# An expert layer in steps of 256 rows instead of 128, with the first layer's weights stationary in TensorE

### What is the reference?

```python
# x: 4 x 1024 x 256 (4096 tokens), E = 16 experts, TOP_K = 4, w1: 16 x 512 x 256, w2: 16 x 256 x 256
x = x + layernorm(attention(layernorm(x)))
t = xf * rsqrt(mean(xf * xf) + EPS) * norm_w
vals, idx = top_k(t @ gate_w.T + gate_b, TOP_K)
gates_k = softmax(vals); G[token, idx] = gates_k
h = einsum('mh,eoh->emo', t, w1) + b1
a = minimum(h[..., ::2], LIMIT)
b = clip(h[..., 1::2], -LIMIT, LIMIT)
act = a * sigmoid(ALPHA * a) * (b + 1.0)          # ALPHA = 1.702, LIMIT = 7
y = einsum('emi,edi->emd', act, w2) + b2
x = x + layernorm(x + einsum('me,emd->md', G, y))
```

### Which lines change?

A step takes 256 rows of one expert, so there are 80 steps; the padding behind each region grows to 256 rows. In the first layer the weights become the stationary operand and the transposed rows the moving one, so its result lies with features on partitions: it needs no second transposition, and the bias becomes one value per partition, which ScalarE and VectorE add while they read PSUM. The bias matmul goes; a table of bias columns for all steps is made once, by a one-hot matmul ahead of the loop. One gelu function (x times sigmoid of 1.702 x), with its result capped, takes the place of clip, sigmoid and one product. The weight address registers are loaded four at a time. The copy of the transposed rows moves from ScalarE to VectorE. Cut to its core (removed functions stand above):

```diff
-    REGION = N + P
+    T = 2 * P
+    REGION = N + T
     RING = 8
-    STEPS = -(-(N * TOP // P + E - 1) // RING) * RING
+    LOADS = 4
+    STEPS = -(-(N * TOP // T + E - 1) // RING) * RING
     ROUNDS = STEPS // RING
-    FIRST, TURN, SECOND = 1, 3, 4
-    SCALE = SECOND + 1
+    FIRST, SECOND, SCALE = 1, 2, 3
+    GELU_MAX = LIMIT / (1.0 + math.exp(-ALPHA * LIMIT))
     ROW = D + 2
     TOKEN, GATE = D, D + 1
     W1PART = C * O
     W2PART = C * D
-    PICK = 2 * (W1PART + W2PART)
-    WE = PICK + P
+    WE = 2 * (W1PART + W2PART)
...
+        bias_cols = wqk[:].rearrange("p w c d -> p (w c d)")[:, 0:O // P * STEPS].rearrange(
+            "p (n s) -> p n s", n=O // P)
...
+        tiles, utp, g_t, b_t, act_t, act_hl = views([RING * 2 * ROW] + 5 * [4 * D])
+        tiles = tiles.rearrange("p (c r n) -> p c r n", c=RING, r=2)
+        utp, act_hl = (v.bitcast(F16).rearrange("p (r n) -> p r n", r=2) for v in (utp, act_hl))
+        g_t, b_t, act_t = (v.rearrange("p (r n) -> p r n", r=2) for v in (g_t, b_t, act_t))
...
-                sp.dma_start(rows[bass.ds(at, P), :], zero_rows[:]).then_inc(pads_written, 16)
+                sp.dma_start(rows[bass.ds(at, T), :].rearrange("(r p) w -> p r w", p=P),
+                             zero_rows[:, :].unsqueeze(1).to_broadcast([P, 2, ROW])).then_inc(pads_written, 16)
...
-                wait(sp, result_sent[c], 16 * m)
-                sp.dma_start(tiles[:, c, :], rows[bass.ds(at, P), :]).then_inc(tile_loaded[c], 16)
...
+                back, before = divmod(c - 2, RING)
+                wait(pool, result_sent[before], 32 * (m + back + 1))
+                for r in range(2):
+                    pool.wait_ge(y_ready, 2 * (m * RING + c) + r + 1)
+                    apart(pool)
+                    pool.indirect_dma_start(
+                        sums[c % 2], bass.IndirectOffsetOnAxis(ap=tiles[:, c, r, TOKEN:TOKEN + 1].bitcast(U32), axis=0),
+                        y_t[:, c % 2, r * D:(r + 1) * D], None, bounds_check=last_token, oob_is_err=False,
+                        compute_op=ALU.add).then_inc(result_sent[c], 16)
...
+            def bias_out():
+                act.wait_ge(bias_cols_done, 1)
+                copy(bias_cols, bank[6][:, 0:O // P * STEPS].rearrange("p (n s) -> p n s", n=O // P)).then_inc(
+                    bias_cols_ready, 1)
+            def scale_result(m, q, c):
+                act.wait_ge(y_done, q + 1)
+                back, before = divmod(c - 2, RING)
+                wait(act, result_sent[before], 32 * (m + back + 1))
+                for r in range(2):
+                    act.activation(y_t[:, c % 2, r * D:(r + 1) * D], bank[6 + c % 2][:, r * D:(r + 1) * D], ACT.Copy,
+                                   scale=tiles[:, c, r, GATE:GATE + 1]).then_inc(y_ready, 1)
+            def high(q, c):
+                act.wait_ge(act_ready, q + 1)
+                wait(act, y_done, q - 1)
+                act.activation(act_hl[:, c % 2, 0:2 * D], act_t[:, c % 2, :], ACT.Copy,
+                               scale=A_SCALE / H_SCALE).then_inc(high_ready, 1)
+            def gelu(q, c):
+                act.wait_ge(ha_done, q + 1)
+                wait(act, act_ready, q - 1)
+                for h in range(C):
+                    at = slice(h * T, (h + 1) * T)
+                    last = act.activation(g_t[:, c % 2, at], bank[2 + c % 2][:, at], ACT.Gelu_apprx_sigmoid,
+                                          bias=bias_cols[:, h, bass.ds(q, 1)], scale=1.0 / H_SCALE)
+                last.then_inc(gelu_done, 1)
             def step(m, c):
...
+                q = m * RING + c
+                if live(q - SCALE):
+                    back, of = divmod(c - SCALE, RING)
+                    scale_result(m + back, q - SCALE, of)
+                if live(q - SECOND):
+                    high(q - SECOND, c - SECOND)
+                if live(q - FIRST):
+                    gelu(q - FIRST, c - FIRST)
+            bias_out()
+            act.activation(square_out[0:1, 0, 0:1], square_out[0:1, 1, 0:1], ACT.Gelu_apprx_sigmoid)
...
+            pe.wait_ge(w_low, 3 * E)
+            pe.wait_ge(experts_ready, 1)
+            pe.matmul(bank[4][0:E, 0:STEPS], ones[0:1, 0:E], step_bf[:, :], start=True,
+                      stop=True).then_inc(experts_spread, 1)
+            pe.wait_ge(onehot_ready, 1)
+            for n in range(O // P):
+                last = pe.matmul(bank[6][:, n * STEPS:(n + 1) * STEPS], b1_split[:, n * P:(n + 1) * P],
+                                 step_onehot[:, :], start=True, stop=True)
+            last.then_inc(bias_cols_done, 1)
             pe.wait_ge(tables_ready, 1)
...
+            pe.wait_ge(bias_cols_ready, 1)
+            def turn_rows(m, q, c):
+                pe.wait_ge(tile_loaded[c], 16 * m + 16)
+                wait(pe, u_copied, q - 1)
                 to = bank[c % 2][:, :].bitcast(F16)
-                for k in range(4):
-                    last = pe.transpose(to[:, k * P:(k + 1) * P], of[:, k * P:(k + 1) * P], ident16[:, :])
+                for r in range(2):
+                    of = tiles[:, c, r, 0:D].bitcast(F16)
+                    for k in range(4):
+                        last = pe.transpose(to[:, k * T + r * P:k * T + (r + 1) * P], of[:, k * P:(k + 1) * P],
+                                            ident16[:, :])
                 last.then_inc(u_turned, 1)
...
+            def first(to, c, half):
+                at = start_of(c)
+                for f in range(C):
+                    n = 0
+                    for h in range(C):
+                        for u_part, w_part in ((0, 0), (1, 0), (0, 1)):
+                            n += 1
+                            last = pe.matmul(to[:, f * T:(f + 1) * T],
+                                             W[:, bass.ds(at + (w_part * W1PART + h * O + half * D + f * P), P)],
+                                             utp[:, c % 2, (2 * u_part + h) * T:(2 * u_part + h + 1) * T],
+                                             start=(n == 1), stop=(n == 3 * C))
+                return last
+            def first_a(q, c):
+                pe.wait_ge(u_copied, q + 1)
+                wait(pe, gelu_done, q - 1)
+                first(bank[2 + c % 2], c, 0).then_inc(ha_done, 1)
+            def first_b(q, c):
+                wait(pe, clipped, q - 1)
+                first(bank[4 + c % 2], c, 1).then_inc(hb_done, 1)
+            def second(q, c):
+                pe.wait_ge(low_ready, q + 1)
+                wait(pe, y_ready, 2 * q - 2)
+                at, to = start_of(c), bank[6 + c % 2]
                 n = 0
                 for h in range(C):
...
+                    for w_part, a_part in ((0, 0), (0, 1), (1, 0)):
+                        for r in range(2):
+                            n += 1
+                            of = (2 * C * a_part + C * h + r) * P
+                            last = pe.matmul(to[:, r * D:(r + 1) * D], act_hl[:, c % 2, of:of + P],
+                                             W[:, bass.ds(at + (2 * W1PART + w_part * W2PART + h * D), D)],
+                                             start=(n == 1), stop=(n > 6 * C - 2), skip_group_check=True)
                 last.then_inc(y_done, 1)
             starts = [pe.alloc_register(f"weights_at{c}") for c in range(RING)]
-            def start_of(c):
-                return pe.snap(starts[c % RING], min_val=0, max_val=(E - 1) * WE)
+            def start_of(slot):
+                return pe.snap(starts[slot % RING], min_val=0, max_val=(E - 1) * WE)
             def step(m, c):
...
+                q = m * RING + c
+                if live(q - FIRST):
+                    first_a(q - FIRST, c - FIRST)
+                if live(q) and c % LOADS == 0:
+                    pe.load(starts[c:c + LOADS], step_at[0:1, bass.ds(q, LOADS)])
+                if live(q):
+                    turn_rows(m, q, c)
+                if live(q - FIRST):
+                    first_b(q - FIRST, c - FIRST)
+                if live(q - SECOND):
+                    second(q - SECOND, c - SECOND)
...
+                own = b1_split[:, :].rearrange("p (c i) -> p c i", c=2)
+                of = bias_f.rearrange("p (i c) -> p c i", c=2)
+                dve.tensor_copy(own[:, 0, :], of[:, 0, :])
+                dve.tensor_scalar(own[:, 1, :], of[:, 1, :], 1.0, H_SCALE, ALU.add, ALU.mult).then_inc(bias_ready, 1)
...
+                dve.tensor_copy(step_bf[:], step_e).then_inc(experts_ready, 1)
                 link(dve.tensor_scalar(step_t, step_e, float(WE), None, ALU.mult))
                 dve.tensor_copy(step_at[:], step_t).then_inc(tables_ready, 1)
+                dve.wait_ge(experts_spread, 1)
+                dve.tensor_scalar(step_onehot[:], bank[4][0:E, 0:STEPS], part_index[0:E, 0:1], None,
+                                  ALU.is_equal).then_inc(onehot_ready, 1)
...
+            def low(q, c):
+                dve.wait_ge(high_ready, q + 1)
```

(193 more changed lines are left out.)

### Where does the old version spend its time?

One profiled execution on the slowest core, in us unless ns is written; L12 is line 12 of the kernel. 1 busy time (PEld: TensorE's weight loads), 2 busy tenths in 40 slices (PEclk: granted clock), 3 DMA queues, 4 the chain that ended last, 5 costly groups with the idle time before them and its releaser, 6 DMA issues.

```text
span 751.9 us, 17130 instructions
## 1 busy us (share of the span) xinstructions
PE 602.0 (80%) x4091; PEld 418.8 (56%) x4092; DVE 560.3 (75%) x1656; ACT 366.6 (49%) x924; POOL 424.8 (56%) x355
## 2 busy tenths in 40 slices
PE   0789597697745004999999999999999999997884
PEld 0678486576644001566666666666666666664553
DVE  6546859869468558788888888888888888888386
ACT  1145364364443010555555555555555555556483
POOL 6101367677675766355555555555555555556574
PEclk9999799698755555899999999999999999999698
DMA  7493432633533443256555655565555656650684
GB/s 246 151 359 103 141 140 86 210 120 105 198 119 121 155 148 91 36 93 101 94 93 91 102 93 95 95 97 95 98 88 94 98 92 98 93 96 15 224 272 176
DMA packets 76332, 94.38 MB, mean 126 GB/s; under 512 B 11472, under 2 KB 61920, under 8 KB 76304
## 3 DMA queue, kind: packets, MB, share of 16 engines
q1 hardware_dynamic: 49424, 60.34, 27.0%
q0 software_dynamic: 26880, 33.72, 25.9%
HBM read 45.49 MB, written 50.61 MB: 128 GB/s over the span
## 4 chain that ended last, share of the span: by engine, by line
PE 62%; DVE 12%; DMA 9%; issue 6%; POOL 5%; ACT 3%; SPq 1%; DVEq 0%; POOLq 0%; ACTq 0%
PE bank L997 24%; PE bank L1018 12%; PE bank L992 5%; PE bank L984 4%; PE bank L878 4%; PE bank L1007 4%; POOL expert_rows L507 3%; PE bank L835 3%; DMA W<-result_sums 2%; DVE W L1265 2%; PE bank L844 2%; DMA result_sums<-area 2%; DMA raw<-in_L_ffn_w 2%; POOL W L576 2%; PE bank L899 1%
## 5 line engine op out<-in xcount | busy, mean ns | idle before, releaser
L555 POOL DMA_INDIRECT result_sums<-area x144 | 222.5, 1545 | 177.1 <-ACT area L741 148.0
L997 PE MATMUL bank<-W,area 128*128 x864 | 214.3, 385 | 0.0
L753 ACT COPY area<-bank 128x512 f16<-128x512 f16 x144 | 84.3, 585 | 179.6 <-PE bank L984 179.6
L507 POOL DMA_INDIRECT expert_rows<-stage,row_i x128 | 128.5, 1004 | 67.0 <-issue 38.2
L997 PEld LDWEIGHTS bank<-W,area 128*128 128x128 f16 x864 | 84.7, 98 | 76.9 <-issue 3.9
L1018 PE MATMUL bank<-W,area 128*128 x864 | 117.8, 273 | 0.0
L1420 DVE TENSOR_SCALAR area<-bank 128x256 f32<-128x256 f32 x144 | 61.1, 424 | 62.3 <-PE bank L997 62.2
L984 PE MATMUL bank<-ident,area 128*128 128x128 f16 x576 | 56.6, 222 | 47.3 <-DMA area<-expert_rows 47.2
L984 PEld LDWEIGHTS bank<-ident,area 128*128 128x128 f16 x576 | 44.7, 99 | 82.8 <-DMA area<-expert_rows 48.6
L1018 PEld LDWEIGHTS bank<-W,area 128*128 128x128 f16 x864 | 78.3, 98 | 6.9 <-issue 0.2
L1439 DVE SCALAR_TENSOR_TENSOR area<-area 128x256 f32<-128x256 f32 x144 | 61.2, 425 | 15.0
(11 more groups left out here) (170 smaller groups left out, 885.1 us busy)
## 6 DMA issues: line engine op xcount, KB each, us to landing
area<-expert_rows SPq DMA_DIRECT2D x144, 129.0 KB, 2.6
raw<-in_L_ffn_w SPq DMA_DIRECT2D x32, 256.0 KB, 3.2
result_sums<-zero_rows SPq DMA_DIRECT2D x2, 4096.0 KB, 22.2
W<-result_sums SPq DMA_DIRECT2D x32, 256.0 KB, 4.8
X<-in_L_attn_x SPq DMA_DIRECT2D x8, 512.0 KB, 4.7
raw<-in_L_ffn_w SPq DMA_DIRECT2D x32, 128.0 KB, 3.5
out<-W SPq DMA_DIRECT2D x8, 512.0 KB, 3.5
result_sums<-area POOLq DMA_INDIRECT x144, 3.9
```

The lines of the kernel that those rows point to most:

```text
L507: pool.indirect_dma_start(rows, bass.IndirectOffsetOnAxis(ap=row_i[:, side, j * TOP + k:j * TOP + k + 1], axis=0), stage[:, j % 2, k, :], ...
L555: pool.indirect_dma_start(sums[c % 2], bass.IndirectOffsetOnAxis(ap=tiles[:, c, TOKEN:TOKEN + 1].bitcast(U32), axis=0), y_t[:, c % 4, :], ...
L753: act.copy(utp[:, c % 2, :], bank[c % 2][:, :].bitcast(F16)[:, 0:4 * P]).then_inc(u_copied, 1)
L997: last = pe.matmul(to, utp[:, c % 2, (2 * u_part + h) * P:(2 * u_part + h + 1) * P], W[:, bass.ds(at + (w_part * W1PART + h * O), O)], sta ...
```

### What were the times without the change?

| what | value |
|---|---|
| median of three executions | 756.95 us (748.81 to 758.80) |
| span of the profiled execution | 751.9 us |
| busy over the span | PE 80%, DVE 75%, POOL 56%, ACT 49% |
| expert stage, 312 to 690 us of the span | PE 375.73, DVE 305.56, ACT 218.69, POOL 216.10 us busy of 378 us; granted clock 1.00; DMA share 0.58 |
| before it, 262 to 312 us | PE 18.05, DVE 34.79 us busy of 50 us; granted clock 0.57 |
| behind it, 690 to 752 us | PE 40.94, DVE 40.84, ACT 36.09, POOL 37.13 us busy of 62 us |

### What did the forecast say?

TensorE was taken as the limit: 80 steps of 4.5 us save 24 us, the start costs 3, fewer load stalls save 5 and less bias splitting 1. Net about 26 off gave 731 us, 8 times in 10 between 715 and 752.

### Faster or slower?

Change in run time: -6.0%.

The kernel after takes 709.6 us (706.11 to 712.31), the kernel before 756.04 us beside it: the ratio is 0.940, with a 95% interval of 0.934 to 0.946. It is faster by about 46 us; 731 us had been forecast, with 715 as the lower end of its range.

What follows compares the result with a forecast made beforehand.

Steps and rivals of the forecast that it cites:

- the price of a step: Expert loop: a new step costs 4.35 to 4.65 us, taken as 4.5; eighty steps cost 360 us, 24 less.
- the start of the loop: Loop start: the row copy now also waits for VectorE, which with a slow clock costs about 3 us.
- TensorE was the limit before: Expert stage, 312 to 690 us: TensorE busy almost throughout at full clock; 144 steps of 2.67 us cost 384.5.
- the other engines would keep up: New step of 4.5 us: VectorE with its wait for ScalarE needs near 4.3, GpSimd's two scatters 3.7.
- The feared price of stationary weights at register addresses: Expert loop: weight loads no longer hide; with its alternative, VectorE's chain at 5.1 us a step, about 778 us; slower 0.12.
- The wait that it feared: Loop start: VectorE reaches its first step only at 295.94 us, and the row copy now waits for that too.
- stalls on loads: Loads in the loop: the deeper ring may spare some 5 us of stalls.
- the early part: Ahead of the loop: less bias splitting early saves perhaps 1 us.

### Why was the prediction right in its direction and wrong in its size?

The forecast was 731 us, between 715 and 752; measured were 709.6. The mechanism was right, and two terms of the sum were mis-sized: the price of a step and the start of the loop.

**The main cause, shown.** The expert loop is set by the columns that TensorE streams, in both kernels. The old step of 128 rows streamed 6,144 columns (eight transposes of 128, seven matmuls of 512, six of 256), the new step of 256 rows 10,240 (eight of 128, 36 of 256). Over 144 and 80 steps that is 884,736 against 819,200, and the steady part of the loop went from 144 x 2.67 = 384.5 us to 80 x 4.375 = 350.0. The 65,536 columns that went are 28 of these 34.5 us, at the new loop's 0.427 ns a column (350.0 us over 819,200). The other 6.5 us are a gap of 0.045 us that each old step had between its six second-layer matmuls and the next group, and that the new step does not have; why was not tried. With as many columns put back into each new step as the bias matmul and the second transposition had cost (2,048), the kernel took 782.5 us instead of 709.6. It then streams as many columns per row as the kernel before, and is slower than that one, since 80 steps of 256 rows carry 11% more rows than 144 of 128. By this count the larger step alone is no gain in columns; keeping the weights stationary, which makes the second transposition and the bias matmul needless, is. A kernel with stationary weights in steps of 128 rows was not run.

**That TensorE was the limit before: right.** Without its bias matmul the old kernel's step fell from 2.67 to 2.45 us, and the kernel took 728.6 us; with two of VectorE's operations cut to a quarter of their columns, it stayed at 2.67 and 754 us.

**That the other engines would keep up: right.** From 296 to 640 us of the kernel after, TensorE waited 0.2 us for VectorE and not at all for a load. VectorE's work and its wait for ScalarE had been put near 4.3 us of a step; they came to 3.4 and 0.93, and the chain just closes in time. How much shorter TensorE's step could get before this chain holds it was not tried. The feared price of stationary weights at register addresses did not come: weight loads of 98 ns hide behind matmuls that start every 109 ns.

**The price of a step: the term that was mis-sized.** A step had been put at 4.35 to 4.65 us and taken as 4.5, with 0.108 to 0.117 us for a matmul of 256 columns. The 0.117 was the old second-layer group's 0.70 us divided by six. But in that group, too, the matmuls started every 0.109 us (the six, of 0.273 each, ended 0.82 us after the first start), and 0.045 us of the 0.70 lay behind the last of them. The new loop's groups of twelve run at 0.109 without that gap, and the step came out at 4.375, at the low end: 80 x 0.125 = 10 us. The Trainium skill, in "TensorE: Matmul & The Clock Gate", section "Wait — 56ns, not 53.3ns?", puts the start-to-start distance of warm matmuls at their columns over 2.4 GHz plus about 2.5 ns; an estimate from that page is 36 x 0.1092 + 8 x 0.0558 = 4.38 us, and the trace agrees, with 4.375 at a granted clock of 1.00.

**The start of the loop: the term with the wrong sign.** For a later start at the slow clock the prediction charged 3 us. The wait that it feared was there (TensorE stood 2.3 us until VectorE's first copy of rows), but the first steps together gave a gain of 4.3. The first four old steps took 16.0 us where four steady ones take 10.7, with a granted clock of 0.50 (the 1.2 GHz level) up to 304.2 us; the first three new ones took 14.1 against 13.1, with 0.63 on the mean up to 296.2. Part of this gain is chance, since the clock rose at another point in each profiled execution: without its bias matmul the old kernel began its loop with four steps of 11.5 us against 9.8 steady, at 0.50 only up to 299.4 us, and the new kernel with single loads of the weight addresses needed 16.7 against 13.1 for its first three, at 0.50 up to 299.

**The other edges.** For stalls on loads 5 us had been credited and for the early part 1. TensorE's waits for loads had been 1.5 us, not 5. In the old loop two steps of each eight were longer by 0.18 us together, about 3 us in all, and the new loop has no such steps. The loop began 4.2 us earlier, and the end took 1.3 longer. All edges together gave 10.3 us, where 3 had been forecast.

**The sum.** The forecast fell short by 21 us: 10.0 from the price of a step, 7.3 from the edges, 1.5 because its own terms make 27.5 us off and not 26, and 2.5 because the two profiled executions lie 44.8 us apart and the measured time 47.3 us under the 756.95 from which the forecast started. Even with its lowest price, 4.35 us a step, the prediction's sum is 719; so the range left 4 us for all that was wrong at the edges.

**The earlier start: seen in traces, not isolated.** The two kernels with the old front part that were run with a cut loop began the loop at 295.5 and 296.3 us, the kernel before at 291.1; three kernels with the new front part began it at 285.5, 286.9 and 288.9. One front part thus varies by 3 to 5 us by itself. Two things changed ahead of the loop. The step tables are shorter (80 against 144 entries: 1.46 us instead of 2.52 for each of four operations), and the one-hot masks of the biases are no longer made by GpSimd at the start. The traces put more of the gain ahead of the tables: the first of the table operations (the rows of padding) came at 245.6, 250.5 and 250.8 us in the old kernels and at 244.5, 241.8 and 243.7 in the new ones, 5.6 us earlier on the mean, and from there to the loop it took 1.6 us less on the mean. No run changed one of the two alone.

**What stays open.** Single loads of the weight addresses left the steady step at 4.375 us, but the kernel took 713.0 us against 709.6, with overlapping intervals. Of the 6.3 us between the profiled executions 4.6 lie ahead of the fourth step, and 1.3 in the loop's last matmuls, which ran at the lower clock.

### What carries over to other kernels?

When TensorE has no idle time in a loop, count the columns of a step, divide by the rate that long rows of matmuls show, and price a change by that; take the gap behind a short group as a term of its own, and do not average it into the rate. Price the start of a loop from more than one execution, since here the clock rose at another point in each. Choosing which operand is stationary decides the layout of the result, and so whether a transposition and a bias matmul are needed at all. Look also for the next limit: at 128 rows a step, taking out the bias matmul laid bare waits for scatters and loads, and TensorE does not wait for loads in the steps of 256 rows.

### What did the hardware show that was not expected?

Three mask operations of GpSimd near the start of the kernel before stretched VectorE's operations beside them. The timelines before and after, for the same eight normalizations:

```profile
12.77 6.42 POOL L532 TENSOR_SCALAR_AFFINE_SELECT W<-W 96x2048 bf16<-96x2048 bf16 x3
...
15.37 5.89 DVE L1152 TENSOR_SCALAR area<-X,mv,rstd_both 128x256 f32<-128x256 f32 x8
```

```profile
12.60 2.66 DVE L1159 TENSOR_SCALAR area<-X,mv,rstd_both 128x256 f32<-128x256 f32 x8
```

They took 5.89 us with GpSimd busy beside the first of them and 2.66 without. The first two took 1.81 and 2.22 us, beside mask operations of 2.0 to 2.1 us each, and the other six, when the masks were done, 0.40 each. So it was in each run: 5.89 to 5.90 us in the three kernels with the masks, 2.66 to 2.67 in the three without. The Trainium skill, in "SBUF — State Buffer", section "Who interferes with whom", says that GpSimd shares a pair of ports with VectorE, and that either blocks the other when VectorE's two-port modes want it; the traces agree with that, but no run here changed this alone.
